# Mamba-2 block with a group-normed second layer on eight cores: B and C as 32 channels by 4 row groups, D·x and the states' part summed on TensorE

## The chip, the cores and the metric

The kernel runs on the 8 cores of one Trainium2 chip (trn2). Each core works on one of the 8 images and nothing is exchanged between cores. A core has five engines that run at the same time, each through its own list of instructions in order, and wait for one another on semaphores: TensorE (PE, with its weight load PEld), VectorE (DVE), ScalarE (ACT), GpSimd (POOL) and SyncE (SP), which here only starts DMAs. The metric is device time in microseconds (us) of the slowest core; lower is better. A measurement of this kernel tells a change of about 0.2% from none.

## The reference, cut to what matters

Per image of 64 x 64 positions and 384 channels. All is float32.

```
xn = groupnorm(x)                          # 32 groups
z, xBC, dt = split(xn @ W_in)              # 768, 768 + 16 + 16, 12 heads
x_in, B, C = split(silu(conv3x3_depthwise(xBC) + b))
dt = softplus(dt + dt_bias);  a = -exp(A_log) * dt
in chunks of 64 positions, per head (64 wide):
  Y = (C B^T * exp(segsum(a))) @ (x_in * dt)      # within the chunk
    + (C * exp(cumsum a)) @ states                # of the chunks before
  states = exp(sum a) * states + (B * exp(sum a - cumsum a))^T @ (x_in * dt)
y = layernorm(Y + D * x_in) * gamma + beta
x1 = x + (y * silu(z)) @ W_out
out = x1 + box filters of groupnorm(x1)    # second layer
```

## The kernel before, in words

The work is in three stages. **Setup** loads x and the weights, takes the group norm, projects `dt` for the whole image, runs softplus on VectorE, and projects and convolves the first tile. **The scan** walks over 8 tiles of 8 image rows (512 positions) and in each over 4 slots of 128 positions; t is the tile, i the slot in it, s = 4t + i. **Layer 1** (the second layer) runs 32 blocks of 128 positions after a second group norm.

The channels stand on the 128 partitions in chunks: 6 chunks (768 channels) of x_in and a seventh chunk that holds B and C, C three times over for three groups of four heads. `conv_in` holds the projected rows with a halo, `conv_out` two tiles of results. The projections `in_proj` (line 532) split float32 into a high and a low part, three products of nine matmuls a chunk.

The depthwise convolution is VectorE's: `conv` (L1042) runs 8 taps of a pair of chunks, one SCALAR_TENSOR_TENSOR of 512 columns a tap and chunk (L1059; the seventh chunk is cut into halves of 256 columns). The first tap is ScalarE's (`first_tap`, line 810). The table `CONV_PARTS` deals the 64 instructions of the next tile out to the four places `conv_part(0..3)` of each slot, by hand.

The order of a slot in the scan is written out by hand on every engine (each has its own `slot`):
- **PE** (line 625): transposes the slot's x_in to position-major into `turned` (L651, with B and C B^T in L652 and L653); sums decays (L671, `ring`) for three groups of heads; in between in_proj chunks and one z or output projection (`filler(MIDDLE)`, L555 and L566); transposes the slot before (`y_transpose`, L574); then 12 heads' products `mix` @ `x_dt` into `y_sums` (L690), three products with the state into `ring` (L706), the other projection part (`filler(LATE)`), and the new states' products (L713).
- **ACT** (line 925): exp of the decays into `mix`, a copy of `turned` to `x_tok`, storing projections to `conv_in`, the layer norm (`y_norm`), SiLU of gates and of convolved chunks, gamma and beta (`y_scale`). A table load stands at each change between exp and SiLU. All its lines are shown as L793, that of the helper `act`.
- **DVE** (line 1154): conv parts; `bc_m` (L1179); `mix` times C B^T, three instructions of 512 columns (L1188); the state part times its decay (L1195); the state's update (L1207); `y_sums` plus that (L1212); the layer norm's statistics (L1216 to L1224); the residual `add_out` (L1062).
- **POOL** (line 447): masks of the decays (`mask_decays`, L421, AFFINE_SELECT), and TENSOR_TENSORs of 768 columns: x_tok * dt, times the decay to the end, D * x_tok (all L444), the scaled state (L468), the sum y + D x (`add_dx`, L406), the low part of z's input (`xz_low`, L411), gating (`gate_rows`, L400); and the root of the layer norm (`ln_root`, L390, L392).

Buffers that tie the slots: one `ring` of two PSUM banks, one `turned`, one `y_sums`; `mix` is filled anew only when the slot before has been summed (`y_summed`).

## Time and profile before

| | us |
|---|---|
| median of 3 runs | 1106.16 |
| the runs | 1105.20 to 1106.22 |
| the profiled execution | 1107.54 |
| its span on the slowest core (core 5) | 1105.7 |
| spans of the 8 cores | 1097.5 to 1105.7 |

The span runs from the first to the last instruction of the slowest core. A row of a group gives how many instructions there are, their busy time and mean duration, and the idle time of the engine just before them with what ended it. The durations of neighbours overlap by some tens of ns, so that the pace of a run of instructions is better read from starts. PEclk is TensorE's granted clock as a share of 2.4 GHz.

### The profile page before, as it was taken

The page shows a single profiled execution, that of the slowest core. Times are in us where ns is not written, and L with a number is a line of the kernel's source. Part 1 is how long each engine was busy: PE and PEld are TensorE (multiplying, and loading weights), DVE is VectorE, ACT ScalarE, POOL GpSimd, SP SyncE. Part 2 cuts the span into 40 slices and gives each one's busy share as a digit, 9 for nine tenths or more (in the row PEclk, how much of TensorE's full clock was granted, in tenths as well). Part 3 has the DMA queues.
Part 4 walks back from the last instruction along what each step waited for, and adds up shares of the span by engine and source line. Part 5 has one row for each costly group of instructions (what it writes and reads, how often), then busy time and mean ns, then how long its engine had stood idle before and what let it go on. Part 6 is the DMA issues. An engine that isn't in the chain of part 4 may idle for free.

```text
span 1105.7 us, 13741 instructions; the slowest of 8 cores (1097.5 to 1105.7 us)
## 1 busy us (share of the span) xinstructions
PE 892.0 (81%) x4895; PEld 725.0 (66%) x4895; DVE 959.2 (87%) x1182; ACT 546.5 (49%) x1001; POOL 653.0 (59%) x555
## 2 busy tenths in 40 slices
PE   0681769798979897989798979897988798869996
PEld 0241647576757675767576757675767676769996
DVE  5699799999989998999899989998999845438997
ACT  0355355435544564446444544454445444228885
POOL 1055468556755675667666666675667676405555
PEclk9995688788878887888788878887888798869998
DMA  8400000000000000000000000000000000001111
GB/s 263 132 1 0 1 1 1 1 15 1 15 1 15 1 15 1 15 0 16 0 15 0 15 1 15 1 15 7 9 9 6 15 1 15 19 13 52 58 59 65
DMA packets 17396, 24.42 MB, mean 22 GB/s; under 512 B 2416, under 2 KB 13616, under 8 KB 17072
## 3 DMA queue, kind: packets, MB, share of 16 engines
q1 hardware_dynamic: 17328, 23.54, 6.7%
q8 instruction: 40, 0.66, 0.2%
q14 instruction: 28, 0.23, 0.1%
HBM read 17.24 MB, written 6.29 MB: 21 GB/s over the span
## 4 chain that ended last, share of the span: by engine, by line
DVE 51%; PE 28%; issue 5%; POOL 3%; ACT 2%; DVEq 0%; POOLq 0%; ACTq 0%
DVE conv_out L1059 28%; DVE mix L1188 14%; PE proj L566 4%; PE ring L706 4%; PE turned L753 4%; PE y_sums L690 3%; PE proj L555 3%; DVE ln_st L1216 2%; PE ring L763 2%; PE y_sums L763 2%; DVE y L1212 2%; DVE y L1195 1%; PE ring L713 1%; PE proj L744 1%; PE proj L768 1%
## 5 line engine op out<-in xcount | busy, mean ns | idle before, releaser
L1059 DVE SCALAR_TENSOR_TENSOR conv_out<-conv_in,w_conv,conv_out 128x512 f32<-128x512 f32 (+1 forms) x496 | 474.0, 1019 | 0.0
L690 PE MATMUL y_sums<-x_scaled,mix 128*128 128x64 f32 x768 | 125.6, 327 | 89.0 <-DVE mix L1188 89.0
L690 PEld LDWEIGHTS y_sums<-x_scaled,mix 128*128 128x128 f32 x768 | 117.6, 237 | 101.2 <-DVE mix L1188 52.1
L1188 DVE TENSOR_TENSOR mix<-mix,bc_m 128x512 f32<-128x512 f32 x96 | 174.1, 1865 | 0.4
L406 POOL TENSOR_TENSOR y<-y,x_tok 128x768 f32<-128x768 f32 x32 | 72.8, 2275 | 147.1 <-DVE y L1195 147.1
L421 POOL TENSOR_SCALAR_AFFINE_SELECT a_tri<-a_hi 128x512 fp32r<-128x512 f32 x96 | 87.2, 909 | 113.6 <-PE ring L671 113.6
L566 PE MATMUL proj<-gate,w_out 128*128 128x256 f32 x540 | 152.5, 447 | 0.0
L566 PEld LDWEIGHTS proj<-gate,w_out 128*128 128x128 f32 x540 | 122.4, 230 | 31.0 <-issue 9.1
L793 ACT ACTIVATE gate<-proj 128x512 f32<-128x512 f32 x48 | 28.4, 592 | 177.0 <-PE proj L555 177.0
L793 ACT ACTIVATE mix<-ring 128x512 f32<-128x512 f32 x96 | 53.7, 592 | 113.4 <-PE ring L671 113.4
L421 POOL TENSOR_SCALAR_AFFINE_SELECT a_tri<-a_lo 128x512 fp32r<-128x512 f32 x96 | 88.3, 920 | 0.0
L793 ACT ACT_TABLE_LOAD x66 | 84.7, 1283 | 2.4 <-PEq L1332 1.3
L793 ACT ACTIVATE y_affine<-turned,chan 128x128 f32<-128x128 f32 x192 | 70.2, 464 | 25.0 <-PE turned L574 25.0
L793 ACT ACTIVATE conv_out<-conv_out,b_conv 128x512 f32<-128x512 f32 (+1 forms) x56 | 37.4, 712 | 84.5 <-DVE conv_out L1059 79.5
L706 PE MATMUL ring<-state,conv_out 16*128 16x256 f32 x192 | 71.2, 644 | 1.6
L1258 DVE RECIPROCAL conv_out<-conv_out 128x384 f32<-128x384 f32 x22 | 55.6, 2537 | 18.4 <-ACT conv_out L793 18.4
L671 PE MATMUL ring<-a_tri,after_r 128*128 128x512 f32 x192 | 59.0, 417 | 8.5 <-ACT mix L793 5.8
L400 POOL TENSOR_TENSOR gate<-gate,y_affine 128x768 f32<-128x768 f32 x32 | 60.0, 1877 | 7.4 <-ACT y_affine L793 7.4
L555 PE MATMUL proj<-xz_hi,w_z_hi 128*128 128x256 f32 x288 | 63.9, 338 | 0.1
L542 PE MATMUL proj<-x_hi,w_xbc_hi 128*128 128x512 f32 x147 | 46.6, 427 | 17.6 <-ACT conv_in L793 17.6
L444 POOL TENSOR_TENSOR x_scaled<-x_tok,dt 128x768 f32<-128x768 f32 x32 | 54.5, 1703 | 10.2 <-ACT x_tok L793 10.2
L555 PEld LDWEIGHTS proj<-xz_hi,w_z_hi 128*128 128x128 f32 x288 | 51.1, 230 | 13.8 <-issue 10.6
(152 smaller groups left out, 1859.3 us busy)
## 6 DMA issues: line engine op xcount, KB each, us to landing
xb<-in_x SPq DMA_DIRECT2D x8, 768.0 KB, 13.8
xres<-in_x SPq DMA_DIRECT2D x16, 384.0 KB, 3.5
out<-gate SPq DMA_DIRECT2D x32, 192.0 KB, 1.9
gate<-in_w_xbc SPq DMA_DIRECT2D x1, 1344.0 KB, 12.0
w_out<-in_w_out SPq DMA_DIRECT2D x1, 1152.0 KB, 12.3
x_scaled<-in_w_z SPq DMA_DIRECT2D x2, 384.0 KB, 8.7
x_tok<-in_w_z SPq DMA_DIRECT2D x1, 384.0 KB, 9.3
xres<-in_band_c SPq DMA_DIRECT2D x1, 220.5 KB, 2.7
```

The costliest lines, as they stand in the source:

```text
L400: e.tensor_tensor(v, v, y_affine[:], ALU.mult).then_inc(rows_gated, 1)
L406: e.tensor_tensor(y_in, y_in, x_tok[:], ALU.add).then_inc(y_terms_added, 1)
L421: e.affine_select(a_tri[:, n % 2, part].rearrange("p (h l) -> p h l", h=HG), a.unsqueeze(2).to_broadcast([P, HG, P]), pattern=[[0, HG], [1 ...
L555: mm = e.matmul(proj[1][:, c * HALF:(c + 1) * HALF], w[:, k, (2 * q + c) * P:(2 * q + c + 1) * P], x[:, k], start=(n == 0 and k == 0), sto ...
L566: mm = e.matmul(proj[1][:, n * HALF:(n + 1) * HALF], w_out[:, k, m * P:(m + 1) * P], gate[:, h, k], start=(k == 0), stop=(k == ZC - 1))
L671: mm = e.matmul(ring[j % 2], after_r[:], a_tri[:, (s * NG + j) % 2, part], start=(part == 0), stop=(part == 1))
L690: mm = e.matmul(y_sums[:, h // (HEADS // 2), at:at + HD], mix[:, h // HG, (h % HG) * P:(h % HG + 1) * P], x_dt[:, h * HD:(h + 1) * HD], st ...
L706: e.matmul(ring[bank][:, at:at + GD], conv_out[q * Q:q * Q + NS, u, ZC, tok], state[q * Q:q * Q + NS, :], start=True, stop=True, tile_posi ...
L793: return e.activation(out, in_, func, **kw)
L1059: e.scalar_tensor_tensor(out=acc, in0=conv_in[:, c, r0 + dy:r1 + dy, dx:dx + W], scalar=w_conv[:, c, tap:tap + 1], in1=acc, op0=ALU.mult, ...
L1188: e.tensor_tensor(v, v, bc_m[:].unsqueeze(1).to_broadcast([P, HG, P]), ALU.mult).then_inc(mix_ready, 1)
L1258: e.reciprocal(rec[:, i % 2], den).then_inc(l1_reciprocal, 1)
```

## The change

- B and C leave the seventh chunk: they are projected for 4 groups of 2 image rows (with halo) side by side as 32 channels by 4 groups on 128 partitions (`bc_proj`), and convolved in 9 instructions of 128 columns (`bc_conv`) in place of 16 of 256. C is copied to its own buffer `cz` by four small matmuls and one ACT copy a tile (`move_c`, `store_c`).
- x_dt is made by DVE straight from PSUM; so is `bc_scaled`, B and C times the two decays of each head. ACT's copy to `x_tok` goes.
- PE sums three terms into `y_sums`: `direct` (x_in times a diagonal matrix of D), `of_state` (scaled C, transposed, times a block-diagonal copy of the state) and `mixed` as before. L706, L1195, L406 and L1212 go, with D * x_tok, x_end and the scaled state.
- ACT gains `store_cs` and `spread_state` a slot; `y_norm` reads PSUM. The states' product is 6 matmuls of 128 columns; the update on DVE is one multiply by a mask and two multiply-adds.
- `gate_rows` and `xz_low` move from POOL to DVE. POOL keeps masks and roots.
- The late projection part is cut in two and put between the heads' products (`late`).
- Setup: dt is projected from the first half of the normed image on; constants needed late are waited for apart; of the first tile's 6 chunks DVE convolves 3, POOL with ACT one, and PE two, with 18 diagonal matrices that ACT makes.

```diff
-CONSTS = ["neg_a", "after", "w_xbc", "w_dt", "w_conv", "b_conv", "dt_bias", "ident", "upto", "ones",
-          *(f"w_z{k}" for k in range(KC)), "d_heads", "chan", "w_out"]
+CONSTS = ["w_dt", "neg_a", "dt_bias", "ident", "after", "w_xbc", "w_bc", "w_conv", "b_conv", "upto", "ones"]
+LATE_CONSTS = ["w_z", "d_chan", "head_mask", "c_sel", "pair_mask", "chan", "w_out"]
...
+            e.wait_ge(conv_first_tap, FIRST_POOL + 1)
+            for tap in range(1, TAPS):
+                e.wait_ge(conv_first_tile_product, tap)
+                if tap > 1:
+                    e.wait_ge(conv_first_tile_added, tap - 1)
+                e.tensor_tensor(acc, acc, x_dt[:, tap % 2, 0:TT], ALU.add).then_inc(conv_first_tile_added, 1)
...
-
-                e.wait_ge(x_copied, s + 1)
-                e.wait_ge(y_summed, START + s)
-                e.wait_ge(x_end_ready, START + s)
-                by_head(x_dt, x_tok[:], dt[:, at:at + HEADS]).then_inc(x_dt_ready, 1)
...
-                e.wait_ge(x_dt_ready, s + 1)
-                e.wait_ge(state_product, START + s)
-                by_head(x_end, x_dt, e_to[:, at:at + HEADS]).then_inc(x_end_ready, 1)
-                by_head(x_tok[:], x_tok[:], d_heads[:]).then_inc(d_x_ready, 1)
...
-                e.tensor_tensor(scaled[:].rearrange("p (h d) -> p h d", h=HG), state[:].rearrange("p (h d) -> p h d", h=HG),
-                                e_all[:, s].unsqueeze(2).to_broadcast([B_AT, HG, HD]), ALU.mult).then_inc(state_scaled, 1)
...
-                if i % 2 == 1 and s + 1 < NSUB:
-                    xz_low((s + 1) // 2)
-                if i == 2:
-                    add_dx(s)
-                if not first:
-                    gate_rows(s - 1, t if i else t - 1, (i - 1) % SUBS)
-                if i != 2:
-                    add_dx(s)
...
+            def bc_proj(tile):
+
+                e.wait_ge(xbc_stored, START + ((tile + 1) * XC if tile else 3) * 2)
+                for k in range(KC):
+                    for g in range(SUBS):
+                        at = tile * TT + (g * ROWS // SUBS - 1) * W
+                        own = proj[0][g * Q:(g + 1) * Q]
...
+                            mm = e.matmul(own[:, 0:BC_ROWS * W], w_bc[:, k], xb[:, k, at:at + BC_ROWS * W], start=(k == 0),
+                                          stop=(k == KC - 1), tile_position=(0, g * Q), skip_group_check=True)
+                mm.then_inc(bc_projected, 1)
...
+                for tap in range(TAPS):
+                    src = conv_in[:, c, tap // 3:ROWS + tap // 3, tap % 3:tap % 3 + W]
+                    mm = e.matmul(turned[:, n], first_diag[:, n, tap], src, start=(tap == 0), stop=(tap == TAPS - 1))
+                mm.then_inc(conv_first_tile_summed, 1)
...
+                middle()
+
+                e.wait_ge(x_transposed_read, START + s + 1)
+                e.wait_ge(decay_exps_ready, s * NG + 2)
+                for j in range(SJ):
+                    mm = e.transpose(ring[1][0:SG, j * P:(j + 1) * P], bc_scaled[:, 1, j * SG:(j + 1) * SG], ident[:])
+                mm.then_inc(c_transposed, 1)
...
-                e.wait_ge(y_ready, START + s)
-                e.wait_ge(x_dt_ready, s + 1)
-                for h in range(HEADS):
-                    if h % HG == 0:
-                        e.wait_ge(mix_ready, s * NG + h // HG + 1)
-                    at = (h % (HEADS // 2)) * HD
-                    mm = e.matmul(y_sums[:, h // (HEADS // 2), at:at + HD],
...
-                                  x_dt[:, h * HD:(h + 1) * HD], start=(h % (HEADS // 2) == 0),
...
+                e.wait_ge(y_normed, START + s)
+                e.wait_ge(d_diag_ready, 1)
+                for c in range(ZC):
+                    direct(c)
+                e.wait_ge(cs_stored, s + 1)
+                e.wait_ge(state_spread, s + 1)
+                for j in range(SJ):
+                    of_state(j)
+                for h in range(0, HG):
+                    mixed(h)
+                late(0)
+                for h in range(HG, 2 * HG):
+                    mixed(h)
+                late(1)
+                for h in range(2 * HG, HEADS):
+                    mm = mixed(h)
                 mm.then_inc(y_summed, 1)
...
-                    e.matmul(ring[bank][:, at:at + GD], conv_out[q * Q:q * Q + NS, u, ZC, tok], state[q * Q:q * Q + NS, :],
-                             start=True, stop=True, tile_position=(q * Q, 0)).then_inc(y_of_state, 1)
-                filler(LATE)
...
-                    mm = e.matmul(ring[1][q * Q:(q + 1) * Q, 0:GD], b_tok[:, i % 2], x_end[:, q * GD:(q + 1) * GD],
-                                  start=True, stop=True, tile_position=(0, q * Q))
+                e.wait_ge(decay_exps_ready, s * NG + 3)
+                for j in range(SJ):
+                    for g in range(PAIR_GROUPS):
+                        pair = j * PAIR_GROUPS + g
+                        mm = e.matmul(ring[0][g * Q:(g + 1) * Q, j * P:(j + 1) * P], bc_scaled[:, 0, pair * Q:(pair + 1) * Q],
+                                      x_dt[:, i % 2, pair * P:(pair + 1) * P], start=True, stop=True, tile_position=(0, g * Q),
+                                      skip_group_check=True)
                 mm.then_inc(state_product, 1)
...
+            def store_cs(s):
+
+                e.wait_ge(c_transposed, s + 1)
+                act(cs[:], ring[1][0:SG, 0:SJ * P].rearrange("p (j l) -> p j l", j=SJ), ACT.Copy).then_inc(cs_stored, 1)
+
+            def spread_state(s):
+
+                e.wait_ge(state_added, START + s)
+                for g in range(PAIR_GROUPS):
+                    own = slice(g * Q, (g + 1) * Q)
+                    a = act(state_diag[own, :, g * P:(g + 1) * P], state[own], ACT.Copy)
+                a.then_inc(state_spread, 1)
...
-                act(y[:], y[:], ACT.Identity, bias=ln_rs[:, 1:2], scale=ln_rs[:, 0:1]).then_inc(y_normed, 1)
+                e.wait_ge(y_transposed, START + sp)
+                act(y[:].rearrange("p (n c) -> p n c", n=2), y_sums[:, :, 0:HB], ACT.Identity, bias=ln_rs[:, 1:2],
+                    scale=ln_rs[:, 0:1]).then_inc(y_normed, 1)
...
+                for tap in range(TAPS):
+                    dy, dx = tap // 3, tap % 3
+                    src = bc_in[:, dy:rows + dy, dx:dx + W]
+                    w = w_conv[:, BC, tap:tap + 1]
+                    if tap == 0:
+                        e.tensor_scalar(acc, src, w, None, ALU.mult).then_inc(bc_tap, 1)
+                    else:
+                        e.wait_ge(bc_tap, t * TAPS + tap)
+                        e.scalar_tensor_tensor(out=acc, in0=src, scalar=w, in1=acc, op0=ALU.mult, op1=ALU.add).then_inc(bc_tap, 1)
...
-                e.wait_ge(x_copied, s + 1)
-                e.tensor_copy(b_tok[:, i % 2, 0:NS], turned[:, 1, HB:HB + NS])
-                e.tensor_tensor(bc_m[:], turned[:, 0, HB:HB + P], upto[:], ALU.mult).then_inc(x_transposed_read, 1)
+                e.wait_ge(x_transposed, s + 1)
+                e.tensor_tensor(bc_m[:], turned[:, 0, HB:HB + P], upto[:], ALU.mult)
+                e.tensor_tensor(bc_scaled[:].rearrange("p k (h n) -> p k h n", n=NS),
+                                turned[:, 1, HB:HB + Q].rearrange("p (k n) -> p k n", k=2).unsqueeze(2).to_broadcast([P, 2, HEADS, NS]),
+                                to_from[:, s].unsqueeze(3).to_broadcast([P, 2, HEADS, NS]), ALU.mult)
+                e.tensor_tensor(x_dt[:, i % 2].rearrange("p (n h d) -> p n h d", n=2, d=HD),
+                                turned[:, :, 0:HB].rearrange("p n (h d) -> p n h d", d=HD),
+                                dt[:, at:at + HEADS].rearrange("p (n h) -> p n h", n=2).unsqueeze(3).to_broadcast([P, 2, HEADS // 2, HD]),
+                                ALU.mult).then_inc(x_transposed_read, 1)
...
-                    e.tensor_tensor(y_in[:, h0 * HD:h1 * HD].rearrange("p (h d) -> p h d", d=HD),
-                                    ring[n][:, 0:(h1 - h0) * HD].rearrange("p (h d) -> p h d", d=HD),
-                                    e_from[:, at + h0:at + h1].unsqueeze(2).to_broadcast([P, h1 - h0, HD]),
-                                    ALU.mult).then_inc(y_of_state_read, 1)
...
-                e.wait_ge(state_scaled, s + 1)
+                if i % 2 == 1 and s + 1 < NSUB:
+                    xz_low((s + 1) // 2)
+
                 e.wait_ge(state_product, START + s + 1)
-                e.tensor_tensor(state[:], ring[1][0:B_AT, 0:GD], scaled[:], ALU.add).then_inc(state_added, 1)
+                e.wait_ge(state_added, START + s)
+                e.tensor_tensor(gained[:], ring[0][0:SG, 0:SJ * P].rearrange("p (j d) -> p j d", j=SJ),
+                                pair_mask[:].unsqueeze(1).to_broadcast([SG, SJ, P]), ALU.mult).then_inc(state_gain, 1)
+                e.wait_ge(state_gain, s + 1)
+                for j in range(SJ):
+                    ins = e.scalar_tensor_tensor(out=state[:, j], in0=state[:, j], scalar=e_all[:, s, j:j + 1], in1=gained[:, j],
+                                                 op0=ALU.mult, op1=ALU.add)
+                ins.then_inc(state_added, 1)
+                if not first:
+                    gate_rows(s - 1, t if i else t - 1, (i - 1) % SUBS)
                 if i == 2:
...
-                e.tensor_tensor(y[:].rearrange("p (n c) -> p n c", n=2), y_sums[:, :, 0:HB],
-                                y_in.rearrange("p (n c) -> p n c", n=2), ALU.add).then_inc(y_ready, 1)
-                e.wait_ge(y_ready, START + s + 1)
+                e.wait_ge(y_summed, START + s + 1)
...
-                    e.bn_stats(ln_st[:, n], y[:, n * HB:(n + 1) * HB]).then_inc(y_stats, 1)
+                    e.bn_stats(ln_st[:, n], y_sums[:, n, 0:HB]).then_inc(y_stats, 1)
```

The table of the convolution's parts becomes, for i = 0 to 3 (pair, from, to; BCP stands for `bc_conv`): `[], (0, 0..4), (0, 4..10), (0, 10..14)`; `(0, 14..16) and (1, 0..3), (1, 3..6), (1, 6..10), (1, 10..12)`; `[], (1, 12..16) and (2, 0..2), (2, 2..7), (2, 7..10)`; `BCP, (2, 10..13), (2, 13..16), []`. On ACT, `store_cs` and `spread_state` come right behind `y_norm`. On PE, `move_c` stands ahead of the transposes of slot i = 0, and `bc_proj` in the place of the seventh chunk's in_proj at i = 2.

## Rows read from the trace of the kernel before

**Rows 1.** Core 5 by stretch: us, PE, PEld, DVE, ACT, POOL busy (x), PEclk, DMA, GB/s.

```profile
0.00:117.27 117.27, 46.58 (x198) 26.29 (x198) 90.67 (x118) 42.40 (x65) 34.08 (x31) 0.86 0.31 93
...
332.00:441.00 109.00, 93.77 (x473) 74.60 (x471) 103.96 (x134) 54.52 (x98) 71.56 (x58) 0.83 0.03 8
...
878.00:948.40 70.40, 62.56 (x373) 51.47 (x373) 39.43 (x61) 35.03 (x64) 51.28 (x51) 0.90 0.04 12
948.40:1105.70 157.30, 134.47 (x1087) 130.69 (x1086) 108.24 (x83) 93.58 (x199) 71.43 (x70) 0.90 0.13 47
```

**Rows 2.** What PE waited for, 223 to 878 us: total, times, longest.

```profile
PE y_sums L690 <- DVE mix L1188: 76.9, 35, 4.0
```

**Rows 3.** PEclk in two more stretches; columns as in rows 1.

```profile
426.00:440.00 14.00, 11.16 (x35) 8.22 (x34) 11.18 (x18) 2.93 (x4) 5.74 (x4) 0.51 0.00 1
...
990.00:1080.00 90.00, 90.00 (x787) 90.00 (x786) 78.39 (x44) 73.06 (x157) 48.78 (x48) 1.00 0.15 54
```

**Rows 4.** Groups of DVE by shape, 223 to 878 us: count, busy us, mean ns, idle.

```profile
L1059 DVE SCALAR_TENSOR_TENSOR conv_out<-conv_in,w_conv,conv_out 128x512 f32<-128x512 f32 x288 | 305.4, 1120 | 0.0
L1188 DVE TENSOR_TENSOR mix<-mix,bc_m 128x512 f32<-128x512 f32 x72 | 130.1, 1859 | 0.2
L1059 DVE SCALAR_TENSOR_TENSOR conv_out<-conv_in,w_conv,conv_out 128x256 f32<-128x256 f32 x96 | 63.6, 732 | 0.0
...
L1212 DVE TENSOR_TENSOR y<-y_sums,y 128x768 f32<-128x768 f32 x25 | 23.6, 943 | 0.0
...
L1179 DVE TENSOR_TENSOR bc_m<-turned,upto 128x128 f32<-128x128 f32 x24 | 6.7, 279 | 0.0
```

**Rows 5.** Busy time of L1059 on DVE in a stretch in which POOL runs nothing.

```profile
98.39:107.00 8.61, 8.61 (x14) 0.50 0.00 0
```

**Rows 6.** Timeline of DVE and POOL: masks alone and beside mix products (start, us).

```profile
442.74 0.63 POOL L421 TENSOR_SCALAR_AFFINE_SELECT a_tri<-a_hi 128x512 fp32r<-128x512 f32 x1 [3.64 <-PE ring L671]
...
451.44 3.19 DVE L1188 TENSOR_TENSOR mix<-mix,bc_m 128x512 f32<-128x512 f32 x3
...
453.01 1.08 POOL L421 TENSOR_SCALAR_AFFINE_SELECT a_tri<-a_hi 128x512 fp32r<-128x512 f32 x1
```

**Rows 7.** Timeline of the last tile: the state's update, then the layer norm's last step.

```profile
931.09 0.42 DVE L1207 TENSOR_TENSOR state<-ring,scaled 96x256 f32<-96x256 f32 x1 [4.47 <-PE ring L713]
...
939.04 1.05 ACT L793 ACTIVATE y<-y,ln_rs 128x768 f32<-128x768 f32 x1
```

**Rows 8.** Timeline of PE: half rate in the first row, full rate in the others.

```profile
434.87 5.30 PE L566 MATMUL proj<-gate,w_out 128*128 128x256 f32 x12
...
464.38 0.87 PE L651 MATMUL turned<-ident,conv_out 128*128 128x128 f32 x6
...
465.66 0.62 PE L555 MATMUL proj<-xz_hi,w_z_hi 128*128 128x256 f32 x3
...
467.92 1.09 PE L671 MATMUL ring<-a_tri,after_r 128*128 128x512 f32 x4
468.85 0.86 PE L542 MATMUL proj<-x_hi,w_xbc_hi 128*128 128x512 f32 x3
...
471.41 5.34 PE L566 MATMUL proj<-gate,w_out 128*128 128x256 f32 x24
...
944.99 0.82 PE L574 MATMUL turned<-ident,y 128*128 128x128 f32 x6
945.64 2.79 PE L690 MATMUL y_sums<-x_scaled,mix 128*128 128x64 f32 x24
948.36 1.45 PE L706 MATMUL ring<-state,conv_out 16*128 16x256 f32 x6
```

**Rows 9.** Setup's timeline: projection of dt, DVE's convolution, the scan's start.

```profile
47.55 5.36 PE L589 MATMUL y_sums<-xb,w_dt 128*32 128x512 f32 x48
...
69.22 44.20 DVE L1059 SCALAR_TENSOR_TENSOR conv_out<-conv_in,w_conv,conv_out 128x512 f32<-128x512 f32 x48
...
114.97 1.54 PE L651 MATMUL turned<-ident,conv_out 128*128 128x128 f32 x6 [14.50 <-ACT bt L793]
```

## What the change was predicted to do

> **What bounds the kernel now.** I began with the busy time of each engine by stretch [rows 1]: the setup to 117.3 us, the tiles of the scan (one of them, 332 to 441, stands for all), the last tile, which has nothing left to convolve or to project for a next one, and the second layer. In the tile DVE is busy 104.0 of 109.0 us, while PE is busy 93.8 at a granted clock of 0.83. Next I read what PE waits for in six tiles [rows 2]: 76.9 us, 12.8 a tile, for DVE's products of `mix`. The third view is the clock around such a wait [rows 3]: in the 14 us around one it is 0.51, the lower of its two levels (1.2 and 2.4 GHz), while 90 us of unbroken work have 1.00. PE's timeline gives the price: 12 instructions of the output projection take 5.30 us in one place and 24 of them 5.34 in another [rows 8]. So a late `mix` costs the wait and then half the pace of what follows it. DVE is the bound, and PE pays twice.
>
> Why DVE is late is in its groups [rows 4]: the convolution's 512 columns take 1120 ns, `mix` 1859. Where POOL stands still, 14 of the same convolution instructions start and end within 8.61 us, 0.66 each (13 full paces and a last one) [rows 5], and three `mix` beside masks alone take 3.19, 1.06 each [rows 6]. POOL's wide two-input work, 71.6 us busy a tile [rows 1], slows DVE's.
>
> **DVE after, per tile.** By the paces that rows show: 48 convolutions x 0.66 = 31.7; 12 `mix` x 0.66 = 7.9. Of the 104.0 now, 61.5 are convolution (369.0 / 6) and 21.7 `mix`; of the other 20.8 the sum `y` goes (3.8 [rows 4]), the state part goes (it reads as many columns from PSUM: 3.8), the state's update goes (4 x 0.42 [rows 7]) and `b_tok` (4 x 0.28): some 10.4 stay. New are, by `y`'s 0.94 for 768 columns and 0.28 for 128 [rows 4]: x_dt 3.8, the gate 3.8, `xz_low` 1.9, `bc_scaled` (384 columns, between the two: 0.54) 2.2, the state's masked gain 1.7, its two multiply-adds 8 x 0.28 = 2.2, `bc_conv` 9 x 0.28 = 2.5. Sum 68.1. POOL keeps 24 masks: `mix` beside masks loses 1.06 - 0.66 = 0.40 an instruction, and with one mask to each of them that is 9.6: 78. The bounds are no loss (68) and a loss of each mask's whole 0.63 [rows 6], 15.1 (83).
>
> The Trainium skill, "SBUF — State Buffer", section "Who interferes with whom", calls the pair of ports that the two engines share an exclusive lock, which a DVE instruction with two SBUF inputs contends for with a GpSimd one that reads SBUF. By a full lock DVE would need the 83 of the upper bound; the measured 0.40 is less than that, and PE's time below is above either, so that the sum stays.
>
> **PE after, per tile**, from starts at full rate [rows 8]. A slot: transposes with B and C 1.28 (464.38 to 465.66); six decays 1.40 (four take 0.93); y's transposes 0.65; `mixed` 2.72. New: `direct`, 12 instructions of 128 columns as in y's transposes, x 0.11 = 1.34; `of_state`, 4 instructions of 384 columns: 5.34 / 24 x 1.5 = 0.33 each, 1.30; C's transposes 2 x 0.11 = 0.22; the states' product, 12 instructions x 0.11 = 1.34 one behind the other or a third of that, 0.45, side by side in three groups: 0.6, since `tile_position` puts them so. Gone are L706 (1.38) and the old product. That is 9.5 a slot, 38.0 a tile. Projections: z 6 x 2.26 = 13.6; output 2 x (5.34 + 2.67) = 16.0; in_proj 2.56 less two decays, 2.10, x 6 chunks = 12.6, the seventh's 2.1 goes. `bc_proj` has 24 instructions of half of 512 columns; in four groups side by side 48 of full width take 5.36 in the setup [rows 9], 0.112 each: 1.3 if columns count, 2.7 if instructions do, 5.3 if they do not run side by side; I take 2.0. `move_c` is 0.3. Sum **82.5**. The same sum for the tile before gives 76.4, so PE gains 6 us of work, and it becomes the bound: 82.5 against DVE's 78.
>
> Clock and hand-offs have no row of their own in such a tile. The bounds are the last tile's 0.90, where PE stands idle 7.8 of 70.4 us [rows 1], and 1.00 [rows 3]. I take the middle, 0.95, as PE's waits should be shorter than there, and 2 us of waits a tile: 82.5 / 0.95 + 2 = 88.7 (84.5 at 1.00; 93.7 at 0.90) for 109.
>
> **Where work moves.** The gate and `xz_low` go onto DVE's queue behind the state's update, ahead of the statistics. From the state's product to the next y_transpose lie then: gain 0.4, multiply-adds 0.6, gate 0.9, in one slot three convolutions (2.0), statistics and root, y_norm (1.05 [rows 7]). Now it is 9.0 us from the state's update to y_norm's end in the last tile [rows 7], with POOL's add of D x in it; without that some 6. PE comes to y_transpose 7 to 13 us behind its product, by the order of its parts, so it is covered; the cover gone, each us late is one us of PE. Behind y_norm on ACT stand `store_cs` and `spread_state` (four activations, some 1.6 us by 0.4 each), for which `of_state` waits. Between lie y's transposes, an in_proj and `direct`, 2.7 to 4.8 us of PE. What is late next is the slot i = 2, where PE has 16.4 to 17.3 us of work and DVE 18.5 to 20.5. ACT is busy 54.5 of 109 [rows 1] and gains three small copies a slot, and loses `x_tok`. The two halves of the late projection part, 2.7 us at most between heads' products, only cost y_sums' readers a later end: nothing, as long as y_norm's chain has its 7 us. Of DMAs none move but constants, which the setup's 0.31 share [rows 1] has room for.
>
> **Ends.** The first tile has no output projection of a tile before in its late parts (8.0 less): 80.4. The last has no in_proj and `bc_proj` (14.6 less): 67.9, at 0.95 and with 3.5 of the longer waits of today's last tile 75, against 70.4 now. The setup: DVE's convolution starts at 69.22 and ends at 113.42 with 48 instructions (0.92 each) [rows 9], and the scan's decays start 3.9 later. With 24 and nine small ones (22.1 + 2.5), and starting some 2 to 3 us earlier as half of dt's projection (5.36 [rows 9]) is taken ahead, it ends at about 91 to 94; 3.9 more is 97.5. ACT has first to make 18 diagonals and POOL's eight products beside its own convolved chunks (its busy share is 42 of 117 now), for which I add 4: 101.3. The bounds are 97.5 and today's 117.3. The second layer stays 157.3.
>
> **Sum.** 101.3 + 80.4 + 6 x 88.7 + 75 + 157.3 = 946.2 us of span. The profiled execution took 1107.54 for a span of 1105.7, 1.8 more, and the median of the runs is 1.4 less than it: **947 us** against 1106.16, 14% less. A measurement tells about 0.2% from none.
>
> **Rivals.**
> - *Everything fits (0.06).* Clock 1.00 and no waits of 2 us: 82.5 x 6, and the ends accordingly, near 900. For it: 1.00 in the second layer. Against: DVE's i = 2.
> - *The wait for `mix` stays, half of it (0.20).* DVE's 78 to 83 a tile are dealt out by hand, and a slot in which they bunch makes PE wait 6.4 us a tile and run at 0.87: 82.5 / 0.87 + 6.4 = 101, 12.5 more in seven tiles, 1035. For it: DVE's slot i = 2. Against: 35 waits in 24 slots now come from a DVE without a free us. With more contention than one mask's 0.40, say the convolution at 0.9, DVE needs 90 and binds: 985. So this case reaches from 985 to 1065.
> - *Slower: `of_state` waits (0.05).* Ahead of all the heads' products PE waits for a chain that goes through four engines: product, DVE's update and gate, statistics, POOL's root behind masks, ACT's y_norm, `store_cs`, `spread_state`. If it is 3.5 us late in each slot, the 2.65 us that half a rate costs on the 12 instructions of an output projection [rows 8] come on top: 6.15 x 4 = 24.6 a tile, x 7.5 tiles = 184, 1131. It decides from (1106 - 947) / 7.5 / 4 = 5.3 us a slot. For it: the chain's 9.0 us today [rows 7]. Against: POOL loses its adds, and PE has 7 to 13 us of other work.
> - *The full clock is not granted (0.05).* PE's work then takes 82.5 / 0.81 + 2 = 103.9, and the time is near 1058. The trace speaks against it: 90 us with PE busy 90 at 1.00 [rows 3], in a stage that all eight cores run. The Trainium skill, "TensorE: Matmul & The Clock Gate", Part 1, has a peak-current limiter that takes a die to 13/16 of the clock when three of its cores run dense matmuls; the row shows no such level here.
>
> The forecast itself, 905 to 985, gets 0.64. The range reaches into the second rival: **905 to 1035** leaves out the fast end, the slower case, the ungranted clock and the upper part of that rival. Faster by over 0.2%: 0.94; within it 0.01; slower 0.05.
>
> **What would show it.** Right: a tile of 85 to 94 us; PE busy over 0.9 of it with a clock over 0.9; convolutions of 512 columns at 0.66 to 0.8, `mix` near 1.06; waits of PE for `mix` under 2 us a tile; first decays near 101. Wrong: convolutions still near 1.1 (something else slows DVE than POOL's two-input work); a wait of 3 us or more at `of_state` or y_transpose with 0.5 behind it; `bc_proj` near 5 us; the setup still at 117.

## The result and the profile after

The changed kernel takes 903.3 to 903.7 us where the kernel before takes 1105.2 to 1106.9: ratio 0.8168, 95% interval 0.8149 to 0.8188, 203 us less. The forecast was 947 with a range of 905 to 1035: the right direction, and PE is the new bound as it said, but it was 44 us too slow, and the time lies 1.5 us below the range. The profiled execution took 903.7; its span is 901.8 us on cores 3 and 7, of which core 7 is shown. In some executions the cores of one die show a lower granted clock, whatever the kernel (two of the changed kernel's four took 923.9 and 948.1 us in this way); below only cores and runs without it are compared, so that the span given for a core can be well below the time of its run.

The first view is the busy time by stretch (the columns of [rows 1]): setup, a steady tile, the last tile, the second layer, and then the four slots of that steady tile one by one.

```profile
0.00:103.90 103.90, 59.68 (x260) 31.48 (x260) 71.08 (x103) 38.21 (x68) 30.51 (x25) 0.96 0.34 105
...
430.60:513.40 82.80, 82.12 (x572) 70.51 (x570) 72.83 (x133) 56.04 (x109) 20.03 (x32) 1.00 0.04 11
676.80:748.90 72.10, 66.48 (x469) 58.25 (x471) 33.14 (x70) 39.15 (x77) 17.01 (x28) 1.00 0.04 12
748.90:901.80 152.90, 129.30 (x1074) 127.21 (x1068) 108.64 (x84) 93.66 (x199) 66.39 (x67) 0.92 0.14 48
...
430.60:451.10 20.50, 20.50 (x151) 18.27 (x150) 19.31 (x38) 11.96 (x25) 4.72 (x8) 1.00 0.08 20
451.10:472.70 21.60, 21.60 (x133) 18.37 (x131) 17.27 (x29) 16.04 (x30) 5.94 (x8) 1.00 0.00 1
472.70:491.50 18.80, 18.12 (x156) 15.38 (x156) 18.66 (x33) 11.75 (x22) 4.75 (x8) 1.00 0.08 23
491.50:513.40 21.90, 21.90 (x140) 18.48 (x138) 17.59 (x37) 16.29 (x32) 4.62 (x8) 1.00 0.00 1
```

Against the tile of [rows 1] PE is now busy 82.1 of 82.8 us, and at a clock of 1.00 where it had 0.83; DVE fell from 104.0 to 72.8, POOL from 71.6 to 20.0. In three of the four slots PE does not stop at all. In the slot i = 2 it stands 0.7 us, and there DVE is busy 18.7 of 18.8: that slot has two bounds at once.

The waits of PE in five tiles (182 to 596 us; total, times, longest), in place of the 76.9 us in six tiles of [rows 2]:

```profile
PE y_sums L692 <- DVE mix L1333: 3.4, 5, 0.7
```

The groups of DVE and POOL in the same five tiles, which answer to [rows 4]:

```profile
L1145 DVE SCALAR_TENSOR_TENSOR conv_out<-conv_in,w_conv,conv_out 128x512 f32<-128x512 f32 x240 | 176.3, 797 | 0.0
L1333 DVE TENSOR_TENSOR mix<-mix,bc_m 128x512 f32<-128x512 f32 x60 | 37.7, 680 | 0.0
...
L1191 DVE SCALAR_TENSOR_TENSOR bc_acc<-bc_in,w_conv,bc_acc 128x128 f32<-128x128 f32 x40 | 19.7, 494 | 1.4
...
L437 POOL TENSOR_SCALAR_AFFINE_SELECT a_tri<-a_lo 128x512 fp32r<-128x512 f32 x60 | 47.4, 791 | 0.0
L437 POOL TENSOR_SCALAR_AFFINE_SELECT a_tri<-a_hi 128x512 fp32r<-128x512 f32 x60 | 39.7, 662 | 309.8 <-PE ring L734 309.8
```

The convolution went from 1120 to 797 ns, `mix` from 1859 to 680. Busy time over count, which leaves out the overlap of neighbours, gives the paces: 0.73 and 0.63.

The timeline shows the setup's end, and then the slot i = 2 of the steady tile:

```profile
71.49 19.11 DVE L1158 SCALAR_TENSOR_TENSOR conv_out<-conv_in,w_conv,conv_out 128x512 f32<-128x512 f32 x24
...
81.00 14.01 POOL L448 TENSOR_TENSOR conv_out<-conv_out,x_dt 128x512 f32<-128x512 f32 x3 [4.87 <-ACT x_dt L853]
...
92.24 0.72 ACT L853 ACTIVATE x_dt<-conv_in,w_conv 128x512 f32<-128x512 f32 x1 [10.70 <-POOL conv_out L448]
...
98.33 0.65 PE L548 MATMUL ring<-bc,c_sel 32*32 32x128 f32 x8 [6.62 <-ACT conv_out L853]
...
103.92 2.07 PE L734 MATMUL ring<-a_tri,after_r 128*128 128x512 f32 x4
...
476.96 4.66 DVE L1145 SCALAR_TENSOR_TENSOR conv_out<-conv_in,w_conv,conv_out 128x512 f32<-128x512 f32 x6
477.34 1.08 POOL L437 TENSOR_SCALAR_AFFINE_SELECT a_tri<-a_lo 128x512 fp32r<-128x512 f32 x1
...
480.14 1.46 PE L685 MATMUL y_sums<-state_diag,cs 96*128 96x384 f32 x4
...
481.54 1.88 DVE L1333 TENSOR_TENSOR mix<-mix,bc_m 128x512 f32<-128x512 f32 x3
482.27 1.10 PE L692 MATMUL y_sums<-x_dt,mix 128*128 128x64 f32 x8 [0.68 <-DVE mix L1333]
483.19 0.60 PE L563 MATMUL proj<-xz_hi,w_z_hi 128*128 128x256 f32 x3
```

In the slot, six convolutions stand in DVE's queue ahead of `mix`; PE has done `of_state` and waits 0.68 us. The masks no longer run beside `mix`: of the 120 masks in the five tiles none does. 65 lie beside DVE instructions with at most one operand in SBUF (the statistics, `bc_scaled`, x_dt and a few more) and take 0.63 us each; 35 lie mostly beside the convolution (0.93 in the mean) and 20 beside `bc_conv` (0.67).

In the setup POOL's three last additions span 14.0 us. By instruction (duration in ns, shortest, median and longest):

```profile
L448 POOL TENSOR_TENSOR conv_out<-conv_out,x_dt x8: 1260/1307/11205, 66.0 to 93.8; 128x512 f32<-128x512 f32 x8
...
L1158 DVE SCALAR_TENSOR_TENSOR conv_out<-conv_in,w_conv,conv_out x24: 733/737/1845, 71.5 to 89.9; 128x512 f32<-128x512 f32 x24
```

One addition takes 11.2 of the 14.0 us: from 81.00 on it stands until DVE's convolutions have ended. ACT waits 10.7 us for it, and PE in turn 6.6 us for ACT.

### The profile page after: what moved, and what is told of

The parts are those of the page before. It is cut to its first block, busy times and chain, and to the rows that moved or that the text cites. A ratio compares the mean times of both kernels' runs of the same rounds, so it can differ in the third digit from the quotient of the medians.

```text
span 901.8 us, 15169 instructions; the slowest of 8 cores (896.1 to 901.8 us)
## 1 busy us (share of the span) xinstructions
PE 820.6 (91%) x5726; PEld 701.2 (78%) x5726; DVE 716.5 (79%) x1165; ACT 554.8 (62%) x1086; POOL 255.5 (28%) x342
## 4 chain that ended last, share of the span: by engine, by line
PE 74%; issue 9%; DVE 8%; POOL 4%; ACT 3%; DMA 2%; SPq 1%; DVEq 0%; POOLq 0%; ACTq 0%
PE proj L576 11%; PE proj L522 9%; PE proj L563 9%; PE y_sums L692 8%; PE turned L813 5%; PE ring L734 3%; PE y_sums L680 3%; PE y_sums L685 3%; DVE conv_out L1145 3%; PE ring L823 3%; PE y_sums L823 2%; POOL a_tri L437 2%; PE proj L509 2%; PE ring L772 2%; PE turned L707 2%
## 5 line engine op out<-in xcount | busy, mean ns | idle before, releaser
L1145 DVE SCALAR_TENSOR_TENSOR conv_out<-conv_in,w_conv,conv_out 128x512 f32<-128x512 f32 x336 | 248.5, 801 | 0.0
L692 PEld LDWEIGHTS y_sums<-x_dt,mix 128*128 128x128 f32 x768 | 97.6, 191 | 17.0 <-DVE mix L1333 8.8
L692 PE MATMUL y_sums<-x_dt,mix 128*128 128x64 f32 x768 | 96.7, 269 | 4.5 <-DVE mix L1333 4.5
L853 ACT ACTIVATE gate<-proj 128x512 f32<-128x512 f32 x48 | 28.4, 592 | 88.8 <-PE proj L563 88.8
L437 POOL TENSOR_SCALAR_AFFINE_SELECT a_tri<-a_lo 128x512 fp32r<-128x512 f32 x96 | 76.7, 799 | 0.0
L1333 DVE TENSOR_TENSOR mix<-mix,bc_m 128x512 f32<-128x512 f32 x96 | 63.1, 707 | 3.5 <-ACT mix L853 3.2
L813 PE MATMUL turned<-xres,conv_out 128*128 128x128 f32 x384 | 49.7, 281 | 0.4 <-ACT conv_out L853 0.4
L563 PE MATMUL proj<-xz_hi,w_z_lo 128*128 128x256 f32 x288 | 49.7, 280 | 0.0
L563 PE MATMUL proj<-xz_lo,w_z_hi 128*128 128x256 f32 x288 | 49.6, 280 | 0.0
L853 ACT ACTIVATE conv_out<-proj 128x384 f32<-128x384 f32 x86 | 36.3, 493 | 20.1 <-PE proj L804 20.1
L680 PEld LDWEIGHTS y_sums<-d_diag,conv_out 128*128 128x128 f32 x384 | 46.9, 191 | 1.9
L734 PEld LDWEIGHTS ring<-a_tri,after_r 128*128 128x128 f32 x192 | 32.3, 191 | 20.3 <-ACT mix L853 11.7
```

The lines of the kernel that those rows point to most:

```text
L437: e.affine_select(a_tri[:, n % 2, part].rearrange("p (h l) -> p h l", h=HG), a.unsqueeze(2).to_broadcast([P, HG, P]), pattern=[[0, HG], [1 ...
L563: mm = e.matmul(proj[1][:, c * HALF:(c + 1) * HALF], w[:, k, (2 * q + c) * P:(2 * q + c + 1) * P], x[:, k], start=(n == 0 and k == 0), sto ...
L680: return e.matmul(y_sums[:, c // KC, (c % KC) * P:(c % KC + 1) * P], conv_out[:, u, c, tok], d_diag[:, c], start=(c % KC == 0), stop=False ...
L692: return e.matmul(y_sums[:, h // (HEADS // 2), at:at + HD], mix[:, h // HG, (h % HG) * P:(h % HG + 1) * P], x_dt[:, i % 2, h * HD:(h + 1) ...
L734: mm = e.matmul(ring[j % 2], after_r[:], a_tri[:, (s * NG + j) % 2, part], start=(part == 0), stop=(part == 1))
L813: mm = e.matmul(turned[:, n, k * P:(k + 1) * P], src[:, i % 2, k * P:(k + 1) * P], band, start=True, stop=True)
```

## The experiments

A slot's length is the time between the first decay products of two slots in PE's timeline.

**1. Is it POOL's wide work that slowed DVE?** In the kernel before, POOL's six TENSOR_TENSORs of 768 columns are cut to 64 (the other 704 columns of these products are left out):

```diff
-                e.tensor_tensor(y_in, y_in, x_tok[:], ALU.add).then_inc(y_terms_added, 1)
+                e.tensor_tensor(y_in[:, 0:HD], y_in[:, 0:HD], x_tok[:, 0:HD], ALU.add).then_inc(y_terms_added, 1)
...
-                return e.tensor_tensor(out.rearrange("p (h d) -> p h d", h=HEADS),
+                return e.tensor_tensor(out[:, 0:HD].rearrange("p (h d) -> p h d", h=1),
```

> The kernel before, with POOL's TENSOR_TENSORs of 768 columns (x_dt, x_end, D x, the sum y + D x, the gate, xz_low) cut to 64 columns; order, waits and all other engines' work stay, and these results are left out. Theory A (POOL's two-input work is what slows DVE): the convolution of 512 columns falls from 1.12 us to 0.66 to 0.80, mix from 1.86 to 0.7 to 1.1, DVE's tile from 104 us to about 73, PE's 76 becomes the bound at a clock near 1.00, the tile falls from 109 to 77 to 83 and the span to 890 to 930. Theory B (DVE is late for its own instructions and the chain of waits): convolution above 1.0, tile above 100, span above 1040.

The runs took 909.5 to 911.8 us. The groups and a tile's busy time on core 5, whose span is 881.5 us:

```profile
L1059 DVE SCALAR_TENSOR_TENSOR conv_out<-conv_in,w_conv,conv_out 128x512 f32<-128x512 f32 x144 | 109.1, 818 | 0.0
L1188 DVE TENSOR_TENSOR mix<-mix,bc_m 128x512 f32<-128x512 f32 x36 | 36.8, 1073 | 0.1
```

```profile
270.50:348.90 78.40, 77.68 (x473) 64.73 (x472) 76.68 (x134) 54.55 (x98) 46.27 (x58) 0.98 0.04 11
```

Theory A: the same instructions of DVE, in the same order, take 76.7 us for 104.0; PE's instructions, 473 as in [rows 1], take 77.7 at a clock of 0.98, and the tile 78.4; the span is 8.5 us below the 890 that theory A gave at the least. Nothing of what the change does on TensorE is in this kernel, and its tile is 4.4 us shorter than the changed kernel's, in which PE has taken over part of the work that is left out here. The convolution of 512 columns and `mix` of a tile went from 72.6 us to 48.6; 24 of the 27 us by which DVE's busy time falls. `mix` keeps 1.07, by all appearance because the masks still lie beside it (they take 0.93 us in the mean here, 0.66 and 0.79 in the changed kernel).

**2. One part of the change alone**: in the kernel before, the gate and `xz_low` are moved to DVE (DVE's queue has them where the changed kernel has them; POOL's sum y + D x, which stood beside them, comes right after the masks).

```diff
+                if not first:
+                    gate_rows(s - 1, t if i else t - 1, (i - 1) % SUBS)
```

> One part of the change alone: in the kernel before, the gate and xz_low go from POOL to DVE. Theory A: POOL's 44 us a tile of wide two-input work cost DVE some 33 us, 0.75 us each; 11 us fewer give back 8.3 and the moved work takes 5.7 of DVE, so the tile falls by 2 to 3 us to 106 to 107 and the span to 1080 to 1095. Theory B (no relief by it): DVE has 5.7 us more, the tile 114 to 116, the span 1140 to 1160.

It took 1086.1 us, set by two cores that are not compared; the other six span 1066.0 to 1074.7 us, against 1097.5 to 1105.7 before. Tiles two to six last 103.2 to 105.5 us on core 4, so that theory A had the direction and too little of the gain (it gave 106 to 107). The view by stretch of about one tile, and the groups of four:

```profile
330.00:433.00 103.00, 93.16 (x460) 73.99 (x459) 96.42 (x139) 52.92 (x97) 60.31 (x53) 0.82 0.02 7
```

```profile
L1037 DVE SCALAR_TENSOR_TENSOR conv_out<-conv_in,w_conv,conv_out 128x512 f32<-128x512 f32 x192 | 189.7, 1049 | 0.0
L1180 DVE TENSOR_TENSOR mix<-mix,bc_m 128x512 f32<-128x512 f32 x48 | 56.2, 1222 | 0.1
```

DVE does more and is busy less: `mix` fell by 0.64 us each, the convolution by 0.07. The part alone, with POOL's sum moved forward in it, is worth some 31 us of the 203.

**3. The same part undone in the changed kernel**: the gate and `xz_low` back on POOL, behind the masks of the next slot.

> The changed kernel with the gate and xz_low back on POOL. Theory A: DVE loses 5.7 us of work and gains some 8 of slowdown (convolution from 0.80 to 0.9 to 1.0), 75 us in all, still below PE's 82: tile 82.8 to 84, span 900 to 915. Theory B (the gate behind masks and roots on POOL comes late for the output projection, or bunched DVE work makes mix late): PE waits over 2 us a tile, clock under 0.95, span over 925.

904.7 us, span 902.9:

```profile
430.00:512.70 82.70, 82.28 (x573) 70.41 (x572) 73.69 (x128) 55.95 (x109) 37.31 (x38) 1.00 0.03 11
```

Theory A: DVE's convolution rises from 797 to 940 ns, and the sum of DVE by only 0.9, to 73.7; PE is the bound either way. Where the gate stands was worth some 31 us in experiment 2, where DVE binds, and is worth nothing here, where it doesn't.

**4. How far is DVE from binding?** One, then three more instructions of 768 columns with two SBUF inputs ahead of `mix` in each slot (1.0 us each; the results are not used).

```diff
                 conv_part(1)
+                for k in range(1):
+                    e.wait_ge(spare_done, s + k)
+                    e.scalar_tensor_tensor(out=spare[:], in0=d_diag[:].rearrange("p c n -> p (c n)"), scalar=w_conv[:, 0, 0:1],
+                                           in1=w_out[:, 0:2].rearrange("p c n -> p (c n)"),
+                                           op0=ALU.mult, op1=ALU.add).then_inc(spare_done, 1)
```

> The changed kernel with one more DVE instruction of 768 columns and two SBUF inputs in each slot, ahead of the mix products (about 1 us, DVE's tile from 72.8 to 77, the 78 that was forecast). Theory A (DVE keeps ahead of PE in each slot, so PE does not stop and has its full clock): tile 82.8 to 84, clock over 0.98, span 900 to 912. Theory B (the forecast's own step: at DVE's 78 us PE has 2 us of waits a tile and a clock of 0.95): tile about 88.7, span about 945.

> The changed kernel with three more DVE instructions of 768 columns in each slot, ahead of the mix products (about 3 us a slot, DVE's tile from 72.8 to some 85, above PE's 82). Theory A: DVE binds, PE waits for mix in every slot and falls to half rate behind the waits: tile 87 to 96, clock 0.85 to 0.95, span 935 to 1000. Theory B (only DVE's sum counts, PE's clock does not matter then): tile 85 to 86, span 915 to 925.

With one: 923.1 us, tile 85.3, DVE busy 76.5. Slots i = 0, 1 and 3 kept their 20.4, 21.6 and 21.9; only i = 2 grew, from 18.8 to 21.3. The view of that slot, and PE's timeline in it:

```profile
482.30:503.60 21.30, 19.69 (x156) 16.94 (x156) 20.08 (x34) 11.72 (x22) 4.76 (x8) 0.92 0.07 21
```

```profile
489.73 1.46 PE L687 MATMUL y_sums<-state_diag,cs 96*128 96x384 f32 x4
492.80 1.10 PE L694 MATMUL y_sums<-x_dt,mix 128*128 128x64 f32 x8 [1.61 <-DVE mix L1343]
493.72 0.80 PE L565 MATMUL proj<-xz_hi,w_z_hi 128*128 128x256 f32 x3
494.32 0.84 PE L565 MATMUL proj<-xz_lo,w_z_hi 128*128 128x256 f32 x3
...
497.68 0.52 PE L565 MATMUL proj<-xz_lo,w_z_hi 128*128 128x256 f32 x3
```

One us more of DVE made the wait 0.9 longer and the slot 2.5 longer: behind the wait three products take 0.84 in place of 0.52, as in the clock of 0.92. Behind the 0.68 us wait of the unchanged slot the same products start at full pace. With three: 949.6 us, span 947.8, tile 88.8 at a clock of 0.96, with DVE busy 83.9, and again almost all of it in i = 2, where PE waits up to 3.9 us for `mix`:

```profile
499.10:523.60 24.50, 20.63 (x155) 17.89 (x155) 22.23 (x36) 11.72 (x22) 4.76 (x8) 0.86 0.06 18
```

For one, the truth lies between the theories: PE does not keep its clock in that slot (0.98 over the tile), but loses 2.5 us a tile and not 6. For three, the tile and span are theory A's, but PE waits for `mix` in i = 2 alone and not in every slot.

**5. Is PE the bound?** The twelve matmuls of D x are left out (y lacks that term).

> The changed kernel without the 12 matmuls a slot of D x (this term is left out of y). Theory A (PE binds alone): 1.34 us a slot fewer, tile 82.8 - 5.4 = 77.4, span 859 to 865, if DVE's 73 us fit. Theory B (DVE's bunched slot i = 2 then makes PE wait, and half rate follows): tile 79 to 82, clock under 0.97, span 870 to 895.

The runs took 896.2 to 903.3 us; the span is 876.9 on core 3, the tile 78.7. By slot:

```profile
416.30:435.40 19.10, 19.10 (x138) 16.92 (x138) 18.89 (x37) 11.86 (x25) 4.72 (x8) 1.00 0.07 22
435.40:455.60 20.20, 20.20 (x120) 16.98 (x118) 17.43 (x31) 16.01 (x30) 6.17 (x8) 1.00 0.00 1
455.60:474.40 18.80, 17.04 (x143) 14.08 (x143) 18.66 (x32) 11.73 (x22) 4.75 (x8) 1.00 0.07 22
474.40:495.00 20.60, 20.60 (x128) 17.17 (x126) 17.63 (x37) 16.26 (x32) 4.62 (x8) 1.00 0.00 1
```

Three slots fell by 1.3 to 1.4 each, as PE's work did; i = 2 did not move: DVE is busy 18.7 in it. The tile fell by 4.1 of 5.4; theory A for three slots, theory B for one, though without a lower clock.

**6. The projection part between the heads' products** is put behind all of them again (`late(0)` and `late(1)` after the last `mixed`).

> The changed kernel with the late projection part behind all twelve heads' products again, in place of between them. Theory A: the interleaved part gives DVE time for the second and third mix product (2 x 1.3 us); without it PE waits up to 1 us for them in each slot, 2 to 4 us a tile, with some half rate: tile 84 to 89, span 910 to 950. Theory B (mix is ready in time anyway): tile 82.8, span 900 to 905.

The runs took 924.2 to 927.2 us. The cores compared span 899.5 to 904.9 us over its three runs, 901.8 in the mean, where the changed kernel's two have 896.1 to 901.8 and 899.0. The tile is 82.9 to 83.0 nearly throughout, and the waits for `mix` are 3.4 us in five tiles, as without this edit. Theory B: the interleaving is worth some 3 us of the span.

**7. D x given back.** POOL makes x_dt times D / dt, DVE adds it to y_sums ahead of the statistics; first in all slots, then only where DVE has room, i = 0, 1 and 3 (with two convolutions dealt from i = 2 to 3).

```diff
+                    e.tensor_tensor(y[:].rearrange("p (h d) -> p h d", h=HEADS), x_dt[:, i % 2].rearrange("p (h d) -> p h d", h=HEADS),
+                                    d_ratio[:, at:at + HEADS].unsqueeze(2).to_broadcast([P, HEADS, HD]), ALU.mult
+                                    ).then_inc(dx_ready, 1)
...
+                    e.tensor_tensor(y[:].rearrange("p (n c) -> p n c", n=2), y_sums[:, :, 0:HB],
+                                    y[:].rearrange("p (n c) -> p n c", n=2), ALU.add).then_inc(y_ready, 1)
```

> The changed kernel with D x made by POOL from x_dt times D / dt (768 columns a slot) and added to y_sums by DVE ahead of the statistics, in place of the matmuls on PE. PE's tile falls from 82.1 to 76.7, DVE's rises from 72.8 by 3.8 and by the slowdown through 7.4 us of POOL's two-input work (5.6 at 0.75 each) to 82. Theory A: DVE binds or nearly so, tile 81 to 86, span 890 to 930. Theory B (POOL's work hardly slows DVE in its place): DVE 77, tile 77 to 79, span 860 to 880.

> The changed kernel with D x made by POOL and added by DVE in the slots i = 0, 1 and 3, where DVE has room, and by PE in i = 2, and with the convolutions dealt as in the run before. Theory A (each slot has its own bound): i = 0, 1, 3 fall by 1.3 us each to 19.2, 20.2, 20.8, i = 2 is 18.1 to 18.8: tile 78.3 to 79, span 870 to 878. Theory B (POOL's two-input work slows DVE so that mix is late in these slots as well): tile 81 to 83, span 890 to 905.

In all slots: 927.1 us, core 7, which is compared, 911.7; i = 0, 1 and 3 fell to 19.2, 20.2 and 20.8, i = 2 rose to 22.5 to 24.1 with a wait of 2.5 us for `mix`. DVE is busy 78.1 of 84.3 us, so its sum still has room and the slot has not: the tile is theory A's, but not by the 82 us of DVE from which it came. In three slots: 894.7 to 898.0 us, ratio 0.8104 (0.8086 to 0.8121), tile 80.0 to 80.7, i = 2 still 19.8 to 20.0 with 1.2 us of wait for `mix`: between the theories.

**8. Two convolutions from i = 2 to i = 3 alone.**

> The changed kernel with two of DVE's convolutions of 512 columns dealt from slot i = 2 to slot i = 3. Theory A (slot i = 2 alone is at DVE's limit, as its 18.8 us did not fall with PE's work): PE's 0.7 us of waits a tile go, i = 2 becomes 18.1, the other three stay at 20.4, 21.6, 21.9, the span falls by about 5 us to 897. Theory B (i = 2 is PE's too): nothing changes, 901 to 903.

Theory B: 902.5 to 903.7, ratio 0.8166 (0.8154 to 0.8179), and i = 2 at 18.8 with the same wait of 0.7. Yet i = 2 is not PE's alone, as experiment 5 shows: the two moved instructions had stood behind `mix`, and what makes PE wait stands ahead of it.

**9. The setup without POOL's share**: the fourth chunk goes to DVE (`FIRST_DVE = 0, 1, 2, 3`, no products on ACT, no additions on POOL).

> The changed kernel whose setup gives the fourth chunk of the first tile to DVE in place of POOL with ACT. Theory A (POOL's adds stand still, 10.7 us in one place, while DVE's two-input convolution holds their shared way to memory, and slow it too): DVE's 32 instructions take 0.66 each, 21.5 us for 19.1, POOL's tail goes, the scan starts 0 to 2 us earlier, near 102 to 104; span 899 to 902. Theory B (POOL's part was real relief): DVE ends 6 us later, the scan starts at 108 or later, span 906 to 908.

```profile
70.11 21.29 DVE L1136 SCALAR_TENSOR_TENSOR conv_out<-conv_in,w_conv,conv_out 128x512 f32<-128x512 f32 x32
```

Theory A: 32 instructions take 21.3 us, 0.67 each. In the changed kernel 24 took 19.1, but not 0.80 each: the first three, beside three of POOL's additions, took 1.7 to 1.8 each, and the other 21, beside the addition that stood still, 0.66. The scan starts at 99.8 on this core, 4.1 us earlier than on the core shown of the changed kernel; over the eight cores it starts at 97.9 to 100.3 in place of 100.5 to 103.9, which is 2.6 in the median and little more than the 0 to 2 of theory A. The time is 901.1 to 902.2, ratio 0.8156 (0.8143 to 0.8170): 1.5 us less, which is inside the 0.2% that a measurement tells from none. On this core and three others the last slot of the seventh tile is 1.7 us longer than in the changed kernel. In both kernels PE waits 1.8 us for ACT's `mix` in that slot; on this core the clock is 0.92 around it (652 to 674 us), in the changed kernel 1.00 (657 to 677 us).

**10. What the experiments point to**: 7's second form and 9, in i = 2 three convolutions moved from ahead of `mix` to behind it, and the last slot's update of the state left away.

```diff
-    [[], [(1, 12, TPP), (2, 0, 2)], [(2, 2, 7)], [(2, 7, 10)]],
-    [[(BCP, 0, TAPS)], [(2, 10, 13)], [(2, 13, TPP)], []],
+    [[], [(1, 12, 15)], [(1, 15, TPP), (2, 0, 6)], [(2, 6, 8)]],
+    [[(BCP, 0, TAPS)], [(2, 8, 11)], [(2, 11, TPP)], []],
```

> D x on POOL and DVE in the slots i = 0, 1 and 3, the first tile's fourth chunk on DVE, the last slot's update of the state left away (nothing reads it), and in slot i = 2 three convolutions moved from ahead of the mix products to behind them, with two more dealt to i = 3. Theory A (in i = 2 PE waits for mix behind the six convolutions that DVE has queued ahead of it): i = 2 falls from 19.8 to 18.1 to 18.8, the tile to 78.3 to 79, the scan starts near 100, the end is 1 us shorter: span 870 to 876. Theory B (the wait only changes its place, as DVE has 78 us of work in a tile): tile 80 to 81, span 885 to 890.

878.1 to 881.2 us, ratio 0.7946 (0.7934 to 0.7957), 25 us less than the changed kernel. A tile on core 5, by slot:

```profile
415.10:434.40 19.30, 19.30 (x138) 16.82 (x138) 19.13 (x33) 12.18 (x25) 6.74 (x9) 1.00 0.06 21
434.40:455.20 20.80, 20.44 (x121) 17.09 (x119) 20.63 (x36) 16.04 (x30) 8.08 (x9) 1.00 0.00 1
455.20:473.90 18.70, 18.03 (x155) 15.34 (x155) 18.32 (x31) 11.87 (x22) 4.75 (x8) 1.00 0.07 22
473.90:494.80 20.90, 20.90 (x128) 17.19 (x126) 18.96 (x39) 16.24 (x32) 7.89 (x9) 1.00 0.00 1
```

No wait for `mix` is left, and i = 2 is 18.3 to 18.7, as theory A had it. The steady tile is 78.5 to 79.7 on the cores 0, 1 and 5, up to 0.7 over what it gave, and the span, 876.4, is at the top.

## Why the forecast came out as it did

| stage | forecast | measured | difference |
|---|---|---|---|
| setup | 101.3 | 103.9 | +2.6 |
| first tile | 80.4 | 78.5 | -1.9 |
| six tiles | 6 x 88.7 = 532.2 | five of 82.8, one of 80.7: 494.5 | -37.7 |
| last tile | 75 | 72.1 | -2.9 |
| second layer | 157.3 | 152.9 | -4.4 |
| span | 946.2 | 901.8 | -44.4 |

**What bounds the kernel before** held: experiment 1 gives PE its 78 us a tile by taking POOL's wide work away and nothing else.

**PE's sum** held: 82.5 forecast, 82.1 measured, so that the prices from rows came out within 0.5% together. Part of that is luck, as misses cancelled: `bc_proj`, taken as 2.0 between 1.3 and 5.3, takes 1.5 (24 instructions from 483.41 on in the trace of experiment 4), and the slot i = 2, for which the text had 16.4 to 17.3 us of PE, takes 18.1.

**The step that failed is "0.95, as PE's waits should be shorter than there, and 2 us of waits a tile".** Measured are 1.00 and 0.7. Of the 5.9 us between 88.7 and 82.8 the clock has 4.3 (82.5 / 0.95 - 82.5), the waits 1.3, and PE's own sum 0.4 (82.5 / 0.95 + 2 is 88.8, so that the 88.7 is 0.1 short). Behind it stands a term of DVE's sum that was mis-sized: 24 masks at 0.40, 9.6 us. Convolution and `mix` together were to take 31.7 + 7.9 + 9.6 = 49.2 and take (176.3 + 37.7) / 5 = 42.8, so the masks cost 3.2. The 0.40 was read where masks lay beside `mix` [rows 6]; in the changed kernel only 7 of a tile's 24 lie beside the convolution and none beside `mix`, which makes, as an estimate, 3.2 / 7 = 0.46 for each of the 7. So the price held and the count did not; a sign that the text gave, `mix` near 1.06, did not come either (0.68). The rest of DVE's sum is 30.0 for 28.5, of which `bc_conv` is 4.2 for 2.5. DVE came to 72.8 instead of 78, which put it below PE in three slots and 0.5 above it in one.

Experiment 4 shows how much hangs on that: at 76.5 us of DVE the tile is 85.3, at 83.9 it is 88.8. On a line between the two, DVE's 78 would make a tile of 86.0. By this estimate the DVE that was forecast too slow has 3.2 of the 5.9 us, and the other 2.7 are the guess of clock and waits itself, which was too slow even for a DVE of 78. The forecast's tile is that of a kernel with three more of these instructions in each slot. What came true is the rival "everything fits", given 0.06 and a time near 900; it was held down by "DVE's i = 2", which costs 0.7 us a tile. The range ended above it, though both of its parts stood in the text: DVE's lower bound of 68 and the clock of 1.00 in [rows 3].

**"What is late next is the slot i = 2"** held, down to its 18.5 us of DVE (18.7 measured): in experiments 4, 5 and 7 it is the slot that sets the tile.

**Where work moves**: y_norm's chain, `store_cs` and `spread_state` stayed hidden; with PE's work cut in experiment 5 by 1.34 us a slot, PE waits 1.1 us for ACT's `state_diag` in i = 2: the cover there was 0.2 us thicker than needed. The slower rival had no part. The rival of a wait for `mix` that stays is there in kind, 0.7 us a tile and not 6.4.

**The first and last tile**: the terms taken out of PE's sum were right; too large was the time at a clock of 0.95. In the first tile PE is busy 76.5 of the 78.5 us at a clock of 0.97 and idle 2.0, as forecast. In the last it is busy 66.5 of 72.1 at 1.00 and idle 5.6, which is more than the 3.5: it waits 3.7 us for ACT's `mix` and 2.0 for POOL's masks before it can go on with the decays. The last tile of before was cut 1.7 us late in [rows 1]: by its first decay product, at 876.3, it lasted 72.1 too, so it neither gained nor lost.

**The setup**: DVE's convolution ended at 90.6, earlier than the 91 to 94 forecast, but the scan began 13.3 us behind it and not 8. POOL's additions, for which the sum has no term, were what ended last; experiment 9 gets 2.6 us of the start back, in the median of the cores, by giving them up. The core shown is the latest of the eight: their scans begin at 100.5 to 103.9, so that 101.3 lies among them.

**"The second layer stays 157.3"** missed the step into it: the first transposes of the second layer come 33.0 us behind the end of the last slot's heads' products in before (948.4), and 29.3 in the changed kernel (748.7). L706, an output projection part and POOL's sum are gone from between, and the last gate takes 0.96 us on DVE where POOL took 1.80. Of the 4.4 us 3.7 are this; it is a term that was left out.

**The full clock** was granted: 1.00 from 182 to 596 us on each of the eight cores, with PE busy 410 of the 414 us, and 0.979 to 0.982 as their means over the whole execution. The limiter that the Trainium skill describes ("TensorE: Matmul & The Clock Gate", Part 1) does not show there. In the setup one of POOL's additions stood for 11.2 us while DVE's two-input convolutions ran, and in the tiles the masks beside DVE instructions with at most one operand in SBUF kept their 0.63 us. The exclusive lock of the Trainium skill ("SBUF — State Buffer", "Who interferes with whom") fits both. The upper bound of 15.1 us counted every mask as locked, where 55 of 120 lie beside two-input instructions, and 3.2 us were measured.

## What to carry to other kernels

When one engine is slowed by another's use of a shared path, count the tile's work at the price that the instruction has alone; a price read beside another instruction holds only where the two will still lie together, so count how often they will. When the bound is about to change engines, make the sum slot by slot, since the slot in which both are equal decides (here one in four, with room for 10 us of DVE in the tile and none in it). And a moved instruction is worth what the bound makes of it: moving the gate gave some 31 us in the kernel before and nothing in the changed one.

## What the runs showed of the hardware that was not expected

- One POOL instruction can stand still for as long as DVE's two-input chain lasts: an addition of 512 columns, 1.3 us in the median, took 11.2 us in the setup, while DVE's convolutions beside it took 0.66 each, as alone. Before that it was shared out otherwise: three additions took 1.3 to 1.5 us each, and the three convolutions beside them 1.7 to 1.8.
- Work of 64 columns on POOL still takes 0.5 to 1.3 us beside a busy DVE (the gate 1.33, y + D x 0.90 in experiment 1), but costs DVE little: convolution 0.82 there against 1.12 with 768 columns.
- In the slot i = 2 of the changed kernel the wait of 0.68 us was followed by z products at full pace; with 1.61 us in its place they took 0.84 us for 0.52, and 0.9 us more of wait made the slot 2.5 us longer. The length of the wait does not decide it alone: behind the 1.8 us in the seventh tile the clock stays at 1.00 in the changed kernel, and on some cores of experiment 9 it does not.
